# Two fused layers on eight cores: a new order of the same instructions in the programs of all five engines

**Profiler page.** The page is one execution under the profiler, slowest core; times in us unless marked ns, Lnnn a source line. Parts: engine busy times, 40 slices in busy tenths (PEclk is TensorE's granted clock), DMA queues, the critical chain, the costliest instruction groups (busy, mean ns, idle before and its releaser), DMA issues.

```text
span 177.1 us, 3557 instructions; the slowest of 8 cores (176.3 to 177.1 us)
## 1 busy us (share of the span) xinstructions
PE 167.7 (95%) x1166; PEld 126.5 (71%) x1166; DVE 135.1 (76%) x398; ACT 101.4 (57%) x213; POOL 73.2 (41%) x91
## 2 busy tenths in 40 slices
PE   7899999999999999998999999999999999999980
PEld 6443455555546655664678999899899999999970
DVE  1435699968489798883427988979999788999884
ACT  2157665875657677779898674655445424243420
POOL 5402769999995799955000152010210820000000
PEclk9999999999999999999999999999999999999999
DMA  5899996000000000000000000000000000000100
GB/s 97 212 253 339 304 350 239 4 0 6 0 4 0 0 4 0 0 0 4 0 2 0 4 2 0 4 0 0 0 4 2 4 0 0 4 4 0 30 4 30
DMA packets 4176, 8.44 MB, mean 48 GB/s; under 512 B 807, under 2 KB 3006, under 8 KB 3774
## 3 DMA queue, kind: packets, MB, share of 16 engines
q1 hardware_dynamic: 3598, 7.75, 14.5%
q10 hardware_dynamic: 560, 0.46, 1.1%
HBM read 7.94 MB, written 0.26 MB: 46 GB/s over the span
## 4 chain that ended last, share of the span: by engine, by line
PE 83%; DVE 6%; DMA 5%; ACT 3%; issue 2%; ACTq 1%; DVEq 0%
PE bank L504 11%; PE bank L486 10%; PE bank L516 9%; PE bank L726 9%; PE bank L613 7%; DMA w_q<-in_w_q 5%; PE bank L711 4%; PE bank L713 4%; PE bank L712 4%; PE bank L455 3%; PE bank L469 3%; PE bank L597 2%; PE bank L464 2%; PE bank L598 2%; PE bank L599 2%
## 5 line engine op out<-in xcount | busy, mean ns | idle before, releaser
L1025 DVE TENSOR_REDUCE nm<-bank 128x1 f32<-128x512 f32 x64 | 42.4, 686 | 10.1 <-PE bank L486 9.7
L504 PE MATMUL bank<-qx,ks 128*128 128x512 f32 x64 | 31.3, 497 | 0.6 <-ACT probs L825 0.6
L825 ACT ACTIVATE probs<-bank 128x512 f32<-128x512 f32 x44 | 25.7, 601 | 10.5 <-PE bank L504 10.2
L920 ACT ACTIVATE gel<-bank,vec 128x256 f32<-128x256 f32 x34 | 16.1, 474 | 26.5 <-PE bank L713 25.8
L486 PE MATMUL bank<-ks,qm 128*128 128x512 f32 x56 | 24.3, 436 | 0.4
L1363 POOL TENSOR_SCALAR rstd<-mv 128x2 f32<-128x2 f32 x8 | 2.1, 267 | 42.9 <-DVE mv L1007 42.9
L726 PE MATMUL bank<-fc,a 128*128 128x128 f32 x120 | 18.5, 276 | 0.6 <-DVE acc L1280 0.5
L504 PEld LDWEIGHTS bank<-qx,ks 128*128 128x128 f32 x64 | 11.9, 188 | 9.9 <-issue 5.1
L1410 POOL TENSOR_TENSOR qx<-qs,vec 128x512 fp32r<-128x512 f32 x16 | 16.9, 1074 | 3.9 <-DVE qs L1032 3.9
L1280 DVE SCALAR_TENSOR_TENSOR acc<-bank,comb,acc 128x128 f32<-128x128 f32 x60 | 18.1, 343 | 0.3 <-PE bank L726 0.2
L613 PE MATMUL bank<-w,hz 128*128 128x128 f32 x128 | 17.3, 279 | 0.3 <-ACT hz L878 0.2
(11 more groups left out here) (226 smaller groups left out, 386.3 us busy)
## 6 DMA issues: line engine op xcount, KB each, us to landing
w<-in_w SPq DMA_DIRECT2D x2, 1024.0 KB, 12.0
fc<-in_fc SPq DMA_DIRECT2D x1, 1920.0 KB, 15.7
fc<-in_fc SPq DMA_DIRECT2D x1, 960.0 KB, 17.9
rows<-in_rows SPq DMA_DIRECT2D x1, 512.0 KB
w_k<-in_w_k SPq DMA_DIRECT2D x1, 256.0 KB, 4.8
w_q<-in_w_q ACTq DMA_DIRECT2D x1, 256.0 KB, 8.0
w_dt<-in_w_dt SPq DMA_DIRECT2D x1, 256.0 KB, 6.9
sfc<-in_sfc SPq DMA_DIRECT2D x1, 256.0 KB, 9.9
```

What stands on the lines that cost most here:

```text
L504: pe.matmul(ps_t[j % 2][:], ks[:, g, kt * P:(kt + 1) * P], qx[:, n % 2, 2 * rp:2 * rp + 2, :], start=True, stop=True).then_inc(t_made, 1)
L825: a.activation(prob(j), ps_t[j % 2][:], ACT.Exp, scale=SCALE).then_inc(exp_done, 1)
L920: a.activation(gel[:, k % RING, :], ps_g[k % RING][:, 0:SH], ACT.Gelu, bias=bias).then_inc(gelu_done, 1)
L1025: v.tensor_reduce(nm[:, n % 2, t, r:r + 1], ps_m[i % 2][:], AX, ALU.max, negate=True).then_inc(s_read, 1)
```

**Starting point.**

| what | us |
|---|---|
| time, median of 3 executions | 180.19 (179.03 to 198.91) |
| the profiled execution's own span, slowest core (core 1) | 177.1 |
| its other cores | 176.3 to 177.1 |
| granted TensorE clock, mean by core | 0.991 to 0.999 |
| busy PE (matmul), PEld (weight load) | 167.7, 126.5 |
| busy DVE, ACT, POOL | 135.1, 101.4, 73.2 |
| transfers | 8.44 MB, the engines busy in the first 31 us |

**Task.**

```python
x: (8, 512, 128) float32                      # one sequence per core
xn = layernorm(x)
s  = ssm(xn)           # projection, causal conv of 4 taps, sigmoid gate, scan 0.9/0.1, projection
f  = layernorm(a + moe(a)), a = layernorm(xn + mha(xn))
                       # mha: 16 heads of 8 within tokens (0..255) and (256..511);
                       # moe: 8 experts 128->256->128, one chosen by a two-step gate
x  = x + s * silu(f)
xn = layernorm(x)
s  = linear_attention(xn)         # 4 heads of 32, relu on q and k, then a projection
f  = experts(xn) + shared(xn)     # 15 geglu experts of 128, the best 3 weighted; shared geglu of 256
x  = x + s * silu(f)
```

**Change tried.** The tables get other numbers; the emitting code, the shapes and the number of instructions are the same. `SHIFT`, `TURN`, `cT1` and the like also set in which order the uses of one bank are counted. `k1_sum` and `q1_sum` are read by nobody.

```diff
--- before.py
+++ after.py
@@ -48,70 +48,56 @@
 EARLY = 4
 WARM = [6, 0, 1]
 UNITS = 17
-SHIFT = [9, 17, 25, 33, 43, 50, 57, 66]
-SHIFTED = [10, 16, 26, 32, 43, 50, 56, 65]
-WEIGHTED = [[22, 24, 24, 24],
-            [32, 32, 32, 32],
-            [36, 42, 42, 42],
-            [46, 46, 50, 50],
-            [55, 55, 58, 58],
-            [60, 60, 65, 65],
-            [74, 74, 74, 74],
-            [87, 87, 88, 88]]
-OUTPUT = [26, 33, 42, 50, 58, 65, 74, 98]
-TURN = [28, 40, 45, 51, 62, 69, 78, 92]
-WRITTEN = [27, 42, 45, 51, 62, 75, 81, 83]
-AT = {"k1": 0, "k1_hi": 0, "k1_sum": 2, "q1": 0, "q1_hi": 2, "q1_sum": 15, "k2": 4, "k2_hi": 8, "k2_sum": 5, "q2": 6,
-      "q2_hi": 11, "q2_sum": 7, "k3": 9, "k3_hi": 13, "k3_sum": 12, "q3": 12, "q3_hi": 15, "q3_sum": 16, "bo": 0,
-      "bo_sum": 5, "conv": 10, "tap0": 11, "tap1": 11, "tap2": 15, "tap3": 17, "tap4": 21, "tap5": 24, "tables": 23,
-      "z0": 29, "z0_end": 30, "z0_tanh": 32, "z0_gate": 34, "z1": 34, "z1_end": 35, "z1_tanh": 41, "z1_gate": 42,
-      "p": 44, "p_end": 48, "scan": 48, "res": 51, "res_sum": 54, "s_turn": 56, "s_tok": 56, "u0": 0, "u1": 3,
-      "v": 0, "u0_sb": 0, "u1_sb": 5, "v_sb": 3, "k1_whole": 1, "q1_whole": 7}
-POST_AT = [{"onT": 53, "on_sb": 55, "proj": 57, "r1": 58, "z": 60, "turn2": 64, "x1": 64, "logits": 66, "group": 70,
-            "gexp": 70, "expert": 72, "eexp": 72, "comb": 72, "cturn": 77, "cT": 84, "bias": 90, "bias_add": 90,
-            "x1_lo": 67},
-           {"onT": 96, "on_sb": 105, "proj": 107, "r1": 108, "z": 123, "turn2": 124, "x1": 126, "logits": 130,
-            "group": 135, "gexp": 137, "expert": 139, "eexp": 141, "comb": 141, "cturn": 152, "cT": 153, "bias": 156,
-            "bias_add": 160, "x1_lo": 132}]
-UP = [[72, 76, 77, 93, 95, 112, 113, 117],
-      [134, 136, 142, 144, 147, 155, 161, 179]]
-HIDDEN = [[73, 75, 97, 102, 109, 114, 115, 120],
-          [132, 138, 150, 151, 154, 166, 167, 174]]
-DOWN = [[76, 89, 94, 99, 116, 122, 127, 129],
-        [139, 145, 148, 157, 163, 168, 182, 183]]
-SUM = [[77, 82, 92, 106, 119, 125, 128, 133],
-       [144, 149, 155, 162, 168, 169, 175, 176]]
-PARTS_HI = [75, 85, 100, 101, 102, 103, 111, 118, 121]
-PARTS_LO = [78, 80, 86, 91, 103, 104, 110, 128, 131]
-TAIL_AT = [{"stats2": 137, "z2": 140, "gain": 140, "tanh": 143, "w": 146, "ws": 146, "stats3": 146, "xn1": 158,
-            "turn4": 158, "xT1": 159, "logits1": 166, "lsub": 165, "lexp": 171, "xT1_lo": 164},
-           {"stats2": 178, "z2": 188, "gain": 189, "tanh": 190, "w": 191, "ws": 194, "stats3": 195, "xn1": 198,
-            "turn4": 201, "xT1": 201, "logits1": 204, "lsub": 204, "lexp": 180, "xT1_lo": 201}]
-GATE1_AT = [{"lsum": 168, "score": 170, "top8": 170, "rep": 170, "mask": 173, "tsum": 177, "comb": 181,
-             "cturn1": 194, "cT1": 193, "bias1": 196, "bias1_sb": 205},
-            {"lsum": 213, "score": 217, "top8": 221, "rep": 224, "mask": 224, "tsum": 225, "comb": 225,
-             "cturn1": 230, "cT1": 234, "bias1": 239, "bias1_sb": 241}]
-LIN_AT = [{"q": 172, "q_sb": 175, "kv": 192, "kv_sb": 204},
-          {"q": 205, "q_sb": 204, "kv": 207, "kv_sb": 207}]
-LIN2_AT = [{"vk": 209, "vk_sb": 209, "num": 211, "on": 211, "oT": 213, "oT_sb": 213, "pr": 223, "s1": 223},
-           {"vk": 221, "vk_sb": 205, "num": 214, "on": 214, "oT": 220, "oT_sb": 220, "pr": 224, "s1": 227}]
-FFN1 = [184, 217]
+SHIFT = [8, 18, 26, 32, 43, 50, 57, 68]
+SHIFTED = [11, 18, 26, 34, 42, 50, 59, 73]
+WEIGHTED = [[19, 22, 24, 26], [32, 32, 32, 32], [40, 42, 42, 42], [46, 46, 50, 50], [53, 55, 58, 58], [60, 65, 65,
+            67], [74, 74, 74, 74], [80, 80, 80, 82]]
+OUTPUT = [28, 35, 42, 49, 58, 66, 74, 92]
+TURN = [29, 37, 44, 52, 62, 69, 77, 96]
+WRITTEN = [30, 41, 45, 52, 63, 76, 79, 91]
+AT = {"k1": 0, "k1_hi": 1, "k1_sum": 21, "q1": 0, "q1_hi": 3, "q1_sum": 1, "k2": 4, "k2_hi": 9, "k2_sum": 5, "q2": 6,
+      "q2_hi": 12, "q2_sum": 7, "k3": 7, "k3_hi": 12, "k3_sum": 12, "q3": 13, "q3_hi": 15, "q3_sum": 15, "bo": 1,
+      "bo_sum": 2, "conv": 12, "tap0": 9, "tap1": 12, "tap2": 15, "tap3": 15, "tap4": 19, "tap5": 24, "tables": 31,
+      "z0": 28, "z0_end": 30, "z0_tanh": 31, "z0_gate": 32, "z1": 34, "z1_end": 36, "z1_tanh": 40, "z1_gate": 40, "p":
+      44, "p_end": 48, "scan": 48, "res": 51, "res_sum": 51, "s_turn": 59, "s_tok": 59, "u0": 0, "u1": 3, "v": 0,
+      "u0_sb": 0, "u1_sb": 9, "v_sb": 1, "k1_whole": 3, "q1_whole": 7}
+POST_AT = [{"onT": 54, "on_sb": 55, "proj": 57, "r1": 58, "z": 61, "turn2": 64, "x1": 65, "logits": 67, "group": 65,
+           "gexp": 68, "expert": 75, "eexp": 72, "comb": 75, "cturn": 75, "cT": 77, "bias": 85, "bias_add": 85,
+           "x1_lo": 75}, {"onT": 105, "on_sb": 110, "proj": 110, "r1": 114, "z": 121, "turn2": 124, "x1": 126,
+           "logits": 128, "group": 133, "gexp": 130, "expert": 138, "eexp": 136, "comb": 142, "cturn": 152, "cT": 153,
+           "bias": 155, "bias_add": 157, "x1_lo": 130}]
+UP = [[72, 75, 77, 88, 97, 107, 111, 117], [137, 138, 141, 148, 152, 155, 161, 173]]
+HIDDEN = [[73, 75, 83, 98, 110, 112, 118, 121], [130, 133, 145, 152, 154, 159, 171, 178]]
+DOWN = [[76, 85, 96, 106, 114, 120, 125, 126], [146, 147, 152, 158, 161, 171, 174, 179]]
+SUM = [[81, 88, 101, 110, 118, 124, 125, 130], [146, 151, 152, 156, 165, 171, 173, 174]]
+PARTS_HI = [72, 85, 90, 94, 108, 109, 113, 115, 118]
+PARTS_LO = [76, 82, 85, 94, 105, 109, 118, 123, 126]
+TAIL_AT = [{"stats2": 136, "z2": 140, "gain": 141, "tanh": 144, "w": 142, "ws": 146, "stats3": 149, "xn1": 155,
+           "turn4": 158, "xT1": 154, "logits1": 161, "lsub": 163, "lexp": 162, "xT1_lo": 156}, {"stats2": 180, "z2":
+           186, "gain": 188, "tanh": 190, "w": 190, "ws": 191, "stats3": 195, "xn1": 199, "turn4": 202, "xT1": 200,
+           "logits1": 205, "lsub": 203, "lexp": 175, "xT1_lo": 201}]
+GATE1_AT = [{"lsum": 166, "score": 167, "top8": 170, "rep": 171, "mask": 172, "tsum": 173, "comb": 179, "cturn1": 190,
+            "cT1": 189, "bias1": 191, "bias1_sb": 206}, {"lsum": 216, "score": 218, "top8": 219, "rep": 224, "mask":
+            224, "tsum": 225, "comb": 227, "cturn1": 230, "cT1": 230, "bias1": 238, "bias1_sb": 239}]
+LIN_AT = [{"q": 185, "q_sb": 185, "kv": 192, "kv_sb": 197}, {"q": 205, "q_sb": 204, "kv": 207, "kv_sb": 207}]
+LIN2_AT = [{"vk": 209, "vk_sb": 210, "num": 211, "on": 211, "oT": 219, "oT_sb": 218, "pr": 222, "s1": 223}, {"vk":
+           238, "vk_sb": 202, "num": 214, "on": 215, "oT": 222, "oT_sb": 224, "pr": 228, "s1": 230}]
+FFN1 = [182, 217]
 RING = 3
 UNIT_DOWN = 5
 UNIT_ADD = 6
 BIAS1 = 10
-FIN_AT = [{"tanh": 229, "gate": 236},
-          {"tanh": 262, "gate": 268}]
+FIN_AT = [{"tanh": 232, "gate": 235}, {"tanh": 267, "gate": 269}]
 END = 270
-FILL = [5, 6, 6, 8, 12, 13, 14, 17, 19, 20]
-W1_HI = [43, 48, 53, 54]
-POOL_AT = {"rest_k1": 0, "rest_q1": 1, "heads1": 2, "pieces0": 3, "heads2": 3, "conv0": 4, "shifted0": 5, "conv1": 5,
-           "pieces1": 6, "conv2": 7, "heads3": 8, "conv3": 9, "shifted1": 10, "pieces2": 10, "conv4": 11,
-           "conv5": 12, "shifted2": 13, "heads4": 14, "xnb": 15, "pieces3": 16, "heads5": 17, "fills": 18,
-           "shifted3": 19, "scale0": 20, "pieces4": 21, "heads6": 22, "shifted4": 23, "scale1": 23, "w1_0": 24,
-           "pieces5": 25, "heads7": 25, "w1_1": 25, "shifted5": 26, "w1_2": 27, "pieces6": 28, "scale2": 29,
-           "w1_3": 30, "shifted6": 31, "rstd1_0": 32, "residual0": 32, "pieces7": 33, "shifted7": 34, "rstd1_1": 35,
-           "residual1": 36, "rstd2_0": 37, "rstd3_0": 38, "rstd2_1": 39, "rstd3_1": 40, "power": 41}
+FILL = [4, 17, 12, 12, 16, 6, 18, 14, 8, 11]
+W1_HI = [45, 53, 56, 57]
+POOL_AT = {"rest_k1": 1, "rest_q1": 1, "heads1": 1, "pieces0": 3, "heads2": 3, "conv0": 3, "shifted0": 5, "conv1": 4,
+           "pieces1": 5, "conv2": 5, "heads3": 7, "conv3": 6, "shifted1": 9, "pieces2": 9, "conv4": 10, "conv5": 11,
+           "shifted2": 16, "heads4": 13, "xnb": 19, "pieces3": 16, "heads5": 17, "fills": 17, "shifted3": 19,
+           "scale0": 38, "pieces4": 23, "heads6": 21, "shifted4": 26, "scale1": 17, "w1_0": 28, "pieces5": 27,
+           "heads7": 26, "w1_1": 30, "shifted5": 27, "w1_2": 36, "pieces6": 27, "scale2": 41, "w1_3": 36, "shifted6":
+           33, "rstd1_0": 32, "residual0": 36, "pieces7": 33, "shifted7": 33, "rstd1_1": 36, "residual1": 38,
+           "rstd2_0": 38, "rstd3_0": 40, "rstd2_1": 41, "rstd3_1": 41, "power": 41}
 POOL_END = 42
 
 
```

**Predicted.** The prediction took TensorE to bound the kernel and summed 180.2 us less 1.0 us (waits during maxima and scores) less 1.5 us (103 to 112 us) to 177.7 us, with a range of 174.0 to 181.3 us.

**Effect.** The kernel now needs 2.4% more time.

The new order takes 183.88 us (median, 183.65 to 184.19) against 179.76, the median of the kernel before with a fourth execution added to the three of the table above. One of those four fell in a slower state of the chip (198.91 us), and every ratio here leaves such executions out: it is 1.0243, 95% interval 1.0197 to 1.0288. That is slower, by about 2%, with the low end of the interval just under 2%, and outside the range of 174.0 to 181.3 us.

A forecast was written before the change was run, and what follows sets the result against it.

The forecast's parts named there:

- TensorE bounds the kernel: Whole kernel: TensorE busy 167.7 us of the 177.1 us span; no instruction removed, so only its waits can change.
- 1 us won of the 5.3 us of loads behind the maxima: Attention maxima and scores: weight loads wait 5.3 us for VectorE; earlier shifted queries were to win about 1 us.
- 1.5 us comes back between 103 and 112 us: Second half's post-attention work and gate among first half's experts: 1.5 us back of some 6.5 us not matmul.
- Nothing in the last stretch: Last stretch, PE busy 12.12 of 17.1 us: second half's units and last gate's order unchanged, so no gain expected.
- The spread of item 6's queries: GpSimd's attention work: one spread of 1.9 us now stands before item 4's pieces, so item 4's shift comes later.
- The strongest way to the other side: VectorE meets instructions placed too early: eight items stalling 0.5 us more each add 4 us, giving 184.2 us.

**Why the prediction was wrong.**

The cause of the 4.6 us is GpSimd's new order. With that order alone in the old kernel (and ScalarE's four roundings that belong to it), everything else untouched, the undisturbed cores took 181.7 us against 176.8, as much as the whole change costs (181.6 against 177.0; cores at a mean granted clock of 0.991 or more). Compared TensorE instruction by instruction, the old kernel with that order falls behind the old kernel by 1.0 us at the first half's normalisation, 1.2 at the first gate, 1.2 at the second half's normalisation and 1.2 at the small instructions after it, each time behind a VectorE instruction that had grown.

The order lets two splits of the experts' weights, a scaling of the second layer's weights and the residuals run in the stretch of 83 to 113 us. There VectorE works on the first layer's gates and normalisations with TensorE waiting behind it, and VectorE's instructions are held to the ends of GpSimd's. Gate operations on eight elements took 0.17 us before and up to 1.21 us after; the second half's normalisation took 1.96 us for two instructions instead of 0.60.

Taken step by step:

- *TensorE bounds the kernel, and the change can only win or lose waits.* Right. Its busy time is 167.5 us after 167.7. (The reading beside it, that the chain from 126 us on is all down matmuls of the second layer's experts, was wrong, though nothing hung on it: in the kernel before they are 27.9% of that stretch and the up matmuls 43.7%.)
- *Taking splits and scalings from between GpSimd's attention work brings the shifted queries sooner; 1 us won of the 5.3 us of loads behind the maxima.* This is the step that failed. It counted what the pieces gave back where they left and nothing for where they went. The wait shrank by 0.6 us, to 4.7, and nothing came of it: TensorE began to turn the first half's normalised tokens at 78.06 us (core 4) where it had begun at 77.56 (core 3 of the kernel before). Four of these pieces put late in the old kernel, alone, cost 2.1 us, and GpSimd's whole new order 4.9 us. The row that called for the question stood in the trace: GpSimd was idle from 83.5 to 101 us, while VectorE made the gate's tiny results for TensorE, and one gate instruction beside a GpSimd spread had already taken 0.60 us instead of 0.17.
- *1.5 us comes back between 103 and 112 us.* Wrong, and by the same error: TensorE's busy time between 100 and 130 us fell by 3.1 us. No row said that the new slots of the experts would be better; that term was a guess from where the idle time lay.
- *Nothing in the last stretch.* Right as far as the traces show: the first gate product of the second layer ended 4.9 us late and the last 5.1 us late, so hardly anything was won or lost between.
- *The spread of item 6's queries, placed ahead of item 4's maxima, delays item 4's shift.* GpSimd's handling of those maxima did come 2.1 us later (56.7 us for 54.6), but its shift was added at the same time, since VectorE takes it at a slot of its own.
- *The strongest way to the other side: each of the eight items' shifts stalls for 0.5 us, 184.2 us.* The total came near the measured 183.9 by luck; the way was another. Undoing item 7's late shift gave 0.7 us back.

How the holding works was told apart by two kernels that put GpSimd work at the same places. With the real pieces, which read SBUF, both the gate and the normalisation stretched, and the span rose by 2.1 us. With memsets of about the same length the gate kept its 0.17 us and only the normalisation stretched (1.66 us), and it rose by 1.0. So a VectorE instruction with two SBUF inputs waits for a GpSimd instruction that reads, and the normalisation, a tensor_scalar on fp32 in SBUF, for either kind. The Trainium skill states in SBUF — State Buffer, Who interferes with whom, that a VectorE instruction with two SBUF inputs contends with a GpSimd instruction that reads SBUF and not with one that only writes it, and that tensor_scalar can enter a two-port mode, in which it contends with GpSimd. These runs agree with both. Applied to the late pieces it would have been the missing rival: the four of them alone cost 2.1 us.

The parts of a schedule did not add. GpSimd's old order put back into the changed kernel gave 1.7 us back, not 4.6. Set against the changed kernel TensorE instruction by TensorE instruction, it wins 3.8 us from the first gate on, where the late pieces had held VectorE, and loses 2.2 us before. Its trace shows 1.3 us of that as TensorE waiting for a normalisation whose rstd (a reciprocal root that GpSimd makes) now stood behind shifted queries that VectorE releases later. Moving one scaling by one place freed the normalisation and caught the gate instead: 181.5 us against 181.6, with clock losses on top. What share each new slot of the other four engines has in the changed kernel stays open, since only GpSimd's order and item 7's shift were tried by themselves; in the old kernel GpSimd's new order leaves nothing over for them.

**What to carry to other kernels.**

When work is moved to an engine's idle time, ask what its neighbour does just then: an idle GpSimd beside a VectorE that TensorE waits for is not free room. Compare the mean duration of the same small instructions before and after; if one has grown, look for the GpSimd instruction that ends where it ends. Orders of engines that feed each other are tuned as a set, so a piece put back at its old slot number is not back at its old place.

**What the runs showed of the hardware.**

- A VectorE instruction with two SBUF inputs of 8 elements a partition took up to 1.61 us instead of 0.17, ending within 0.1 us of the GpSimd instruction beside it. Reductions and reciprocals (0.16 and 0.20 us) were not held, nor was the experts' sum, with one operand in PSUM (0.61 us for two in the kernel before, from 103.39 us, beside GpSimd's residual from 103.14 us).
- A memset on GpSimd held none of the gate's two-input instructions (0.17 us each) and did hold the fp32 tensor_scalar (1.66 us for two instead of 0.60).
- A longer wait cost twice: where TensorE was busy 1.45 us of 4, the granted clock was 0.57 over the next 4 us, and cores with such a fall took 2.0 us more. In the changed kernel itself, with TensorE busy 8.26 us of the 10 from 80 us, none of the 32 cores fell.
